# Relation sums begun inside the mixing stage, GRU weights and expert loads in shared rows, no GpSimd drain around the experts

**Trace summary.** How to read it: one execution, slowest core, us unless ns; L and a number is a source line. 1 busy time by engine, 2 the same in 40 slices (tenths; PEclk the granted TensorE clock), 3 DMA queues, 4 the chain that set the end, 5 groups by cost and what they waited for, 6 DMA issues and landing times. The chain is left out here.

```text
span 1848.4 us, 34449 instructions
## 1 busy us (share of the span) xinstructions
PE 1479.0 (80%) x8498; PEld 1034.4 (56%) x8499; DVE 874.4 (47%) x2506; ACT 481.4 (26%) x1231; POOL 336.8 (18%) x391
## 2 busy tenths in 40 slices
PE   4795999989998999939999504997998639999920
PEld 3674744475446655428998501444665618999820
DVE  6896822333233477752222174111788452222248
ACT  2563400031002211104444332000222404444421
POOL 3000300021001200014545300000000504555420
PEclk9755999999999999959999856998999559999965
DMA  3000321132113322213233273002221225332444
GB/s 117 0 0 19 112 66 51 46 109 82 51 45 93 104 84 87 77 56 104 92 112 114 62 242 112 23 26 100 67 69 43 97 92 177 113 113 91 131 120 129
DMA packets 134622, 158.41 MB, mean 86 GB/s; under 512 B 16929, under 2 KB 119698, under 8 KB 134258
## 3 DMA queue, kind: packets, MB, share of 16 engines
q1 hardware_dynamic: 122642, 125.59, 21.5%
q0 software_dynamic: 11840, 32.12, 5.7%
q10 hardware_dynamic: 96, 0.20, 0.0%
HBM read 103.12 MB, written 57.93 MB: 87 GB/s over the span
## 5 line engine op out<-in xcount | busy, mean ns | idle before, releaser
L876 PE MATMUL agg_ps<-parts,counts 128*128 128x512 f16 x1875 | 410.5, 380 | 8.7 <-PEq L653 8.0
L876 PEld LDWEIGHTS agg_ps<-parts,counts 128*128 (+1 forms) x1875 | 183.6, 98 | 227.6 <-issue 13.6
L1419 PE MATMUL experts_ps_h<-experts_xT,experts_up 128*128 128x128 f32 x1824 | 227.9, 279 | 14.6 <-issue 12.3
L1419 PEld LDWEIGHTS experts_ps_h<-experts_xT,experts_up 128*128 128x128 f32 x1824 | 222.9, 194 | 28.8 <-issue 20.6
L1427 PE MATMUL experts_ps_y<-experts_down,experts_hT 128*128 128x256 f32 x912 | 217.2, 381 | 0.3 <-ACT experts_hT L1444 0.2
L1444 ACT ACTIVATE experts_hT<-experts_ps_h,experts_b_col 128x128 f32<-128x128 f32 x456 | 165.5, 368 | 182.4 <-PE experts_ps_h L1419 157.3
L876 PE MATMUL agg_rel_ps<-parts_rel,counts 128*128 128x512 f16 x625 | 136.7, 382 | 91.4 <-PEq L1521 91.4
L1427 PEld LDWEIGHTS experts_ps_y<-experts_down,experts_hT 128*128 128x128 f32 x912 | 165.3, 191 | 19.1 <-ACT experts_hT L1444 1.1
L876 PEld LDWEIGHTS agg_rel_ps<-parts_rel,counts 128*128 (+1 forms) x625 | 61.4, 98 | 166.6 <-issue 94.0
L1382 POOL DMA_INDIRECT chosen<-experts_y,experts_row x116 | 114.6, 988 | 145.2 <-issue 106.7
L1371 POOL DMA_INDIRECT experts_fetched<-tokens,experts_index x120 | 116.1, 967 | 98.8 <-ACT experts_x L1448 43.2
(11 more groups left out here) (299 smaller groups left out, 1772.1 us busy)
## 6 DMA issues: line engine op xcount, KB each, us to landing
combine_y<-chosen SPq DMA_DIRECT2D x100, 128.0 KB, 2.2
own<-proj_own SPq DMA_DIRECT2D x75, 128.0 KB, 1.7
agg_own<-own SPq DMA_DIRECT2D x75, 128.0 KB, 2.1
experts_up<-in_L_ffn_w SPq DMA_DIRECT2D x16, 512.0 KB, 4.1
experts_down<-in_L_ffn_w SPq DMA_DIRECT2D x16, 512.0 KB, 5.2
h<-agg_out SPq DMA_DIRECT2D x50, 128.0 KB, 1.7
proj_h<-h SPq DMA_DIRECT2D x50, 128.0 KB, 2.0
experts_up<-in_L_ffn_W SPq DMA_DIRECT2D x8, 512.0 KB, 4.1
```

Of the source, the lines that this page charges most:

```text
L876: last = nc.tensor.matmul(ps[b][:], cst.counts[:, s, bass.ds(t * P, P)], parts[:, s, :], start=s == 0, stop=s == NT - 1)
L1419: last = nc.tensor.matmul(ps_h[c][:, 0:P], up[b][:, i, c * P:(c + 1) * P], xT[:, i, :], start=i == 0, stop=i == KD - 1)
```

**Old kernel.**

| what | value |
|---|---|
| time, median of 3 runs | 1849.55 us (1849.21 to 1850.64) |
| the profiled execution | 1850.25 us, its span 1848.4 us |
| TensorE busy over the span | 1479.0 us (80%) |
| VectorE, ScalarE, GpSimd busy | 874.4, 481.4, 336.8 us |
| first mixing stage (`combine0_`), first load to last write of `parts_rel` | 1059.87 to 1133.93 us |
| relation sums (`agg_rel_`), first matmul to the last eviction's end | 1134.2 to 1271.9 us |
| granted TensorE clock from 1134 to 1138 us, and from 1138 to 1142 us | 0.56, then 1.00 |
| store of a tile of sums to DRAM, from issue to landing | 1.7 us (median of 25) |
| last GpSimd transfer issued by the second experts, and the first load of the stage behind them | 1774.37 and 1778.64 us |

**Reference program.**

```python
def _L0_ffn_ref(x, ...):
    ...
    for e in range(E):
        h = jax.nn.gelu(jnp.einsum('bsd,dh->bsh', xn, W1[e]) + b1[e], approximate=False)
        y_e = jnp.einsum('bsh,hd->bsd', h, W2[e]) + b2[e]
        y = y + y_e * w_full[..., e, None]
    return y

def _L1_gnn_ref(h, relvectors, w_ih, w_hh, b_ih, b_hh, edge_src, edge_dst, edge_rel):
    msg = h[edge_src] + relvectors[edge_rel]
    red = jax.ops.segment_sum(msg, edge_dst, num_segments=h.shape[0])
    return _gru_cell(red, h, w_ih, w_hh, b_ih, b_hh)

def reference(x, src, dst, edge_type_16, ...):
    x = x + _L0_gnn_ref(_layernorm(x, axis=-1), ...)
    x = x + _L0_ffn_ref(_layernorm(x, axis=-1)[None], ...)[0]
    x = x + _L1_gnn_ref(_layernorm(x, axis=-1), ...)
    x = x + _L1_ffn_ref(_layernorm(x, axis=-1)[None], ...)[0]
    return x
```

**Modification.** The mixing stage and the relation sums become one block, `relate`. As soon as both halves of a source tile are written, TensorE adds that source to targets 0 to 7, which hold all eight PSUM banks; with the last source these eight sums are complete, and VectorE and the queue take them out one after the other through two buffers. Targets 8 to 24 are summed as before, in two banks; target 8 waits until seven of the first eight are out. The 1.5 MB of GRU weights are loaded once the mixing has ended, into rows that stay allocated for the whole kernel and that before serve the GraphSAGE layers, three of the experts' four weight buffers and the mixing. The blocks of `route` and `run_experts`, in both mixtures, end without GpSimd's drain. In the last `combine`, which is now a function for the final stage alone, the load of gamma goes out behind the first tile's loads and not ahead of them.

```diff
@@ -1132,7 +1127,7 @@
-        with nc.Block() as block:
+        with nc.Block(no_gpsimd_drain=True) as block:
...
-def open_experts(ctx, nc, cst, tag, experts, w1, w2, b1, buffers):
+def open_experts(ctx, nc, cst, tag, experts, w1, w2, b1, buffers, shelf=()):
...
-    weights.up = [sb(f"up{b}", [P, KD, HID]) for b in range(buffers)]
-    weights.down = [sb(f"down{b}", [P, KH, D]) for b in range(buffers)]
+    homes = list(shelf) + [sb(f"rows{b}", [P, KH * D])[:] for b in range(2 * buffers - len(shelf))]
+    weights.up = [homes[2 * b].rearrange("p (k h) -> p k h", k=KD) for b in range(buffers)]
+    weights.down = [homes[2 * b + 1].rearrange("p (k d) -> p k d", k=KH) for b in range(buffers)]
...
-        with nc.Block() as block:
+        with nc.Block(no_gpsimd_drain=True) as block:
...
+def relate(nc, ins, cst, dr, plan, parts, w_rows):
+    rels = slice(REL_ROW, REL_ROW + N_REL)
+    HEAD = 8
...
+        B = 4
+        y = [[w_rows[:, c, b, :] for c in range(2)] for b in range(B)]
+        x = [w_rows[:, b // 2, B + b % 2, :] for b in range(B)]
+        ps = [ctx.enter_context(nc.psum_tensor(tag + f"ps{b}", [P, 2 * D], F32)) for b in range(HEAD)]
...
+        def sums_loop(engine, step):
+            for t in range(HEAD):
+                step(t, t // 2, t % 2, t)
+            with engine.Fori(HEAD // 2, NT // 2) as k:
+                for b in range(2):
+                    step(k * 2 + b, k, b, b)
+            step(NT - 1, NT // 2, 0, 0)
...
+                def store_sums(t, k, b, bank):
+                    sp.wait_ge(red_ready, t + 1)
+                    sp.dma_start(dr.red[rows(t), :], out[b][:]).then_inc(red_stored[b], 16)
...
+                store_normed(NT - 1, NT - 1)
+                load_gru_rows(sp, ins, cst, w_rows)
+                sums_loop(sp, store_sums)
...
+                def source(s):
+                    for d in range(HEAD):
+                        last = nc.tensor.matmul(ps[d][:], cst.counts[:, bass.ds(s, 1), d * P:(d + 1) * P].rearrange("p a d -> p (a d)"),
+                                                tile_of(parts, s), start=at_start(s), stop=isinstance(s, int) and s == NT - 1)
+                        if isinstance(s, int) and s == NT - 1:
+                            last.then_inc(summed, 1)
+                pe.wait_ge(lo_ready, 1)
+                source(0)
+                with pe.Fori(1, NT - 1) as s:
+                    pe.wait_ge(lo_ready, s + 1)
+                    source(s)
+                pe.wait_ge(lo_ready, NT)
+                pe.wait_ge(rels_ready, 1)
+                source(NT - 1)
+                def step(t, k, b, bank):
+                    if isinstance(t, int) and t < HEAD:
+                        return
+                    pe.wait_ge(red_ready, t - 1)
+                    for s in range(NT):
+                        last = nc.tensor.matmul(ps[bank][:], cst.counts[:, s, bass.ds(t * P, P)], parts[:, s, :],
+                                                start=s == 0, stop=s == NT - 1)
+                    last.then_inc(summed, 1)
+                sums_loop(pe, step)
...
+                def keep_sums(t, k, b, bank):
+                    dve.wait_ge(summed, t + 1)
+                    if early(t - 2):
+                        dve.wait_ge(stored[b], 16 * uses(b))
+                    else:
+                        dve.wait_ge(red_stored[b], k * 16)
+                    nc.vector.tensor_copy(mixed[b][:], ps[bank][:, 0:D])
+                    dve.drain()
+                    nc.vector.scalar_tensor_tensor(out[b][:], ps[bank][:, D:2 * D], 1.0 / LO_SCALE, mixed[b][:], ALU.mult,
+                                                   ALU.add).then_inc(red_ready, 1)
+                dve.drain()
+                sums_loop(dve, keep_sums)
...
+def load_gru_rows(sp, ins, cst, w_rows):
+    for i, n in enumerate(("L1_gnn_w_ih", "L1_gnn_w_hh")):
+        sp.dma_start(w_rows[:, i], ins[n].rearrange("(g p) d -> p g d", p=P)).then_inc(cst.gru_rows_loaded, 16)
...
-                for i, n in enumerate(("L1_gnn_w_ih", "L1_gnn_w_hh")):
-                    sp.dma_start(w_rows[:, i], ins[n].rearrange("(g p) d -> p g d", p=P)).then_inc(w_loaded, 16)
...
-                pe.wait_ge(w_loaded, 32)
+                pe.wait_ge(cst.gru_rows_loaded, 32)
...
+        w_rows = sb("gru_rows", [P, 2, 3 * KD, D])
...
+                cst.layer_weights = w_rows[:, 0, 0:2 * KD, :].rearrange("p (k c) d -> p k (c d)", k=KD)
+                cst.layer_bias = w_rows[:, 0, 2 * KD, :]
+                cst.layer_rows = [w_rows[:, 1, i, :] for i in range(3 * KD)]
...
-                                           ins["L0_ffn_b1"], 2)
+                                           ins["L0_ffn_b1"], 2, shelf=[
+                                               w_rows[:].rearrange("p i c d -> p (i c d)")[:, i * KH * D:(i + 1) * KH * D]
+                                               for i in range(3)])
...
+                cst.gru_rows_loaded = cst.semaphores.stage("gru_rows_")("loaded")
                 with nc.sbuf_tensor("parts_rel", [P, NT, 2 * D], F16) as parts:
-                    combine(nc, cst, dr, "combine0_", plan, source=dr.x1, target=dr.x2, parts=parts, normed_out=dr.hn,
-                            relvectors=ins["L1_gnn_relvectors"])
-                    aggregate(nc, ins, cst, dr, "agg_rel_", parts, dr.red, relations=True)
+                    relate(nc, ins, cst, dr, plan, parts, w_rows)
-        gru(nc, ins, cst, dr, dr.red, dr.hn, dr.x2, x3, stats3)
+        gru(nc, ins, cst, dr, w_rows, dr.red, dr.hn, dr.x2, x3, stats3)
```

More of the change, by code:

```diff
@@ L657, in load @@
                 def load(t, b):
-                    sp.dma_start(h[b][:], source[rows(t), :]).then_inc(h_loaded[b], 16)
+                    sp.dma_start(h[b], source[rows(t), :]).then_inc(h_loaded[b], 16)
                 def step(k, b):
@@ L794, in aggregate @@
         sem = cst.semaphores.stage(tag)
-        own, total, out = pair("own", [P, D]), pair("total", [P, D]), pair("out", [P, D])
+        own, total, out = cst.layer_rows[0:2], pair("total", [P, D]), pair("out", [P, D])
         ps = bank("ps", [P, 2 * D])
@@ L801, in aggregate @@
             E, router, router_bias, gamma, beta, logit = mixture
-            before, inner, xn = pair("before", [P, D]), pair("inner", [P, D]), pair("xn", [P, D])
+            before, inner, xn = cst.layer_rows[2:4], pair("inner", [P, D]), pair("xn", [P, D])
             xT = pair("xT", [P, KD, P])
             stats = [pair("outer_stats", [P, 10]), pair("inner_stats", [P, 10])]
-            weights, bias, scale, shift = sb("router", [P, KD, E]), sb("bias", [P, E]), sb("gamma", [P, D]), sb("beta", [P, D])
+            weights, bias, scale, shift = sb("router", [P, KD, E]), sb("bias", [P, E]), *cst.layer_rows[4:6]
             ps_t, ps_l = bank("ps_t", [P, KD, P]), bank("ps_l", [P, BANK])
@@ L819, in load @@
                 def load(t, b):
-                    sp.dma_start(own[b][:], dr.own[rows(t), :]).then_inc(loaded[b], 16)
+                    sp.dma_start(own[b], dr.own[rows(t), :]).then_inc(loaded[b], 16)
                     if residual is not None:
-                        sp.dma_start(before[b][:], residual[rows(t), :]).then_inc(loaded[b], 16)
+                        sp.dma_start(before[b], residual[rows(t), :]).then_inc(loaded[b], 16)
                 def store_tokens(u, b):
@@ L829, in step @@
                     t = k * 2 + b
-                    sp.wait_ge(taken if relations else ready, t + 1)
+                    sp.wait_ge(ready, t + 1)
                     sp.dma_start(target[rows(t), :], out[b][:]).then_inc(stored[b], 16)
-                    if not relations and not past(t + 2):
+                    if not past(t + 2):
                         load(t + 2, b)
@@ L835, in step @@
                         store_tokens(t - 1, 1 - b)
-                if not relations:
-                    load(0, 0)
-                    load(1, 1)
+                load(0, 0)
+                load(1, 1)
                 if next_layer is not None:
@@ L946, in step @@
                     dve.wait_ge(loaded[b], (k + 1) * (16 * per_tile))
-                    last = nc.vector.scalar_tensor_tensor(out[b][:], total[b][:], cst.inv_deg[:, bass.ds(t, 1)], own[b][:],
+                    last = nc.vector.scalar_tensor_tensor(out[b][:], total[b][:], cst.inv_deg[:, bass.ds(t, 1)], own[b],
                                                           ALU.mult, ALU.add)
@@ L954, in step @@
                         dve.drain()
-                        last = nc.vector.tensor_tensor(out[b][:], out[b][:], before[b][:], ALU.add)
+                        last = nc.vector.tensor_tensor(out[b][:], out[b][:], before[b], ALU.add)
                     last.then_inc(ready, 1)
@@ L1485, in _ @@
                 dve.sem_inc(x_ready, 1)
-def combine(nc, cst, dr, tag, plan, source=None, target=None, parts=None, normed_out=None, relvectors=None, tokens=None,
-            base=None, gamma=None, output=None):
-    final = output is not None
```

(142 more changed lines are left out.)

119 lines of the change are left out of this document (51 added, 68 removed).

**Outcome.** Change in run time: -2.6%.

The changed kernel takes 1803.55 us (median of 4, 1799.52 to 1804.24) where the kernel before takes 1849.57 us: the ratio is 0.9744, with a 95% interval of 0.9731 to 0.9756. The profiled execution took 1803.43 us, its span 1801.7 us, 46.7 us less than before.

What follows compares the result with a forecast made beforehand. It took the kernel to be held by mixing and sums running one after the other on different engines; gains of 33.7 + 8 + 2 + 6.5 = about 50 us gave 1800 us, 8 in 10 between 1789 and 1812.

Steps and rivals of the forecast that it cites:

- The main cause: Relation sums: 200 of 625 matmuls, 43.7 us, move under the mixing; only the last source, about 2 us, sticks out.
- The 0.218 us for one matmul: Relation sums: one of the 625 matmuls costs 136.68 / 625 = 0.218 us at full clock.
- The clock in the mixing: Mixing: TensorE falls behind, regains full clock; the opposite case, also after the eviction gap, would end near 1910 us.
- The new gap: Target 8 waits for seven evictions, about 9.3 us, so TensorE stands for about 8 us.
- the sums: Mixing and relation sums: net gain of 43.7 - 2 - 8 = 33.7 us.
- The drain: Behind the first experts: GpSimd's 11.07 us silence shrinks without the drain, gaining 8 us.
- the three other block ends: Remaining block ends that lose GpSimd's drain: 2 us more gained in all.
- the gap behind the second experts: Behind the second experts: about 3.3 us of GpSimd silence, the comparison for the 11.07 us behind the first.
- The GRU's start: GRU's first matmul waits 7.1 us after the issue of its weights; loading them early gives 6.5 us.

**Why the prediction was right, and where its terms were off.**

The forecast was 1800 us, in a range of 1789 to 1812; measured were 1803.55 us.

**The main cause.** The kernel is faster because 200 of the 625 matmuls of the relation sums now run in a stage in which TensorE stood still. With everything else kept and only this overlap undone, the kernel took 1842.87 us, 39.3 more. The mixing does not notice: 74.05 us before, 73.99 after. The forecast had 43.7 us for these matmuls, less 2 for those of the last source tile, which can only start when the mixing has ended: 41.7. Measured are 41.2 us (the stretch from the last source to the last sum is 148.6 us without the overlap and 107.4 with it). That the two are so close is in part luck: run on their own, the 200 matmuls began at the half clock and took 46.2 us, and the gap behind them was 2.5 us shorter than in the changed kernel. The 0.218 us for one matmul, which the forecast called its cost at the full clock, was the mean of a stretch that began at 0.56 of it; at a granted clock of 1.00 one costs 0.216 us, and the 200 cost 43.1 and not 43.7.

**The clock in the mixing.** The forecast feared that TensorE, idle for a third of each source, would stay at half speed, and held it unlikely: it expected TensorE to fall behind at the half clock, so to become busy, and to get the full clock back. The trace shows that. The rows are the mixing, the eviction, and the GRU's first large matmuls; each has its length, the busy time of TensorE, of its weight loads, VectorE, ScalarE and GpSimd, and at the end the granted clock, the busy share of the DMA engines and GB/s:

```profile
1067.00:1125.00 58.00, 43.05 (x185) 17.65 (x183) 47.26 (x148) 23.10 (x68) 0.00 (x0) 1.00 0.72 220
1127.00:1137.00 10.00, 0.00 (x0) 0.00 (x0) 4.18 (x12) 0.00 (x0) 0.00 (x0) 0.72 0.45 151
1242.00:1248.00 6.00, 6.00 (x14) 3.27 (x14) 0.00 (x0) 1.17 (x2) 0.00 (x0) 0.54 0.29 98
```

From 1067 to 1125 us the granted clock was 1.00 with TensorE busy for 43.05 of 58 us. Before that TensorE had stood idle for 20.6 us, and from 1063 to 1067 us, with its first matmul at 1063.4, the mean was 0.55 and it was busy for 3.64 of the 4 us, so it ran nearly all of this at 1.2 GHz and without a rest; from there to the eviction it ran at 2.4 GHz. Behind the eviction, at the lower level, the weight loads of one matmul and the next started 0.43 us apart (1137.53, 1137.96, 1138.38); at the full clock 417 matmuls took 90.00 us, 0.216 us each. The Trainium skill, page "TensorE: Matmul & The Clock Gate", section "Wait — 56ns, not 53.3ns?", has 426.7 ns and about 215.7 ns from start to start for 512 columns; the trace agrees with both.

**The new gap.** The forecast counted 8 us in which TensorE waits for seven evictions. Measured: 10.32 us. This step was mis-sized, and for a reason that the forecast did not have: the queue had just been given 1.5 MB of GRU weights, and the first store of a sum landed 4.2 us after its issue and not 1.7, so that the third eviction, whose buffer this store empties, waited 3.47 us for it:

```profile
1122.35 0.44 SPq L1823 DMA_DIRECT2D gru_rows<-in_L_gnn_w_ih  x1
...
1122.83 0.58 SPq L1823 DMA_DIRECT2D gru_rows<-in_L_gnn_w_hh  x1
...
1126.30 11.89 SPq L1548 DMA_DIRECT2D red<-relate_out  x8
...
1130.58 0.42 DVE L1699 COPY relate_mixed<-relate_ps 128x256 f32<-128x256 f32 x1 [3.47 <-DMA red<-relate_out]
```

With the weights loaded behind these stores the wait was 7.8 us, as forecast, and the kernel took 1800.18 us. Most of the gap comes from a condition stricter than it need be: with target 8 waiting for the one bank it takes, and target 9 for its own, TensorE waited 2.32 us and the kernel took 1791.2 us. The stretch of the sums is 30.5 us shorter than before, where the forecast had 33.7; 2.3 of these 3.2 us are the longer gap.

**The drain.** The forecast read the 11.07 us of silence behind the first experts as GpSimd's drain, and counted 8 us for it and 2 us for the three other block ends whose drain is gone. The first was near: 9.1 us, and with the drains put back the gap returns to 11.07 us. The second was too low. All four drains together cost 15.1 us (1818.61 against 1803.55), so the other three are worth about 6. Between the traces of the kernel before and of the changed one 1.7 us lie at the first routing, 2.8 at the second, and 1.3 at the end of the second experts. At a routing's end only part of the drain is gained: behind the second one the next stage now begins with GpSimd's last issue, where with the drain it began 4.4 us behind it, but its first copy of the experts' rows then waits 3.27 us for GpSimd. The forecast took the gap behind the second experts, 3.3 us from the end of GpSimd's last issue to the next stage, for what a block's end costs anyway; it held a drain too, and is 2.0 us without one.

**The GRU's start.** The forecast took the 7.1 us wait for the weights as a gain of 6.5 us. Here its step failed: the first sum of gates comes only 2.4 us sooner after the block's start (16.50 and not 18.88 us). It read which wait ended last and not which would be next. Next were the rows of the first tile, issued after two bias loads of 384 KB, and TensorE stood idle until they landed, 3.07 us:

```profile
1234.48 0.35 SPq L1873 DMA_DIRECT2D gru_bias<-in_L_gnn_b_ih  x1
...
1234.88 0.42 SPq L1873 DMA_DIRECT2D gru_bias<-in_L_gnn_b_hh  x1
...
1241.81 2.15 PE L1904 MATMUL gru_ps_t<-ident,gru_x 128*128 128x128 f32 x8 [3.07 <-DMA gru_before<-x]
...
1243.75 5.46 PE L1916 MATMUL gru_ps_g<-gru_wT,gru_xT 128*128 128x512 f32 x8
```

After this pause the granted clock was 0.54 from 1242 to 1248 us, and the first eight large matmuls took 5.46 us where they take 3.70 at the full clock. With the biases issued behind the first six row loads the first sum of gates came 11.6 us after the start, the kernel took 1797.66 us, 5.9 less (about 1 us of it is not the edit's: the kernel before, measured beside it, was 1.1 us faster too), and both effects were gone. The Trainium skill, page "DMA: Bandwidth & Descriptors", section "Queues, rings and completion order", says that each DMA engine takes a ring's descriptors in order; by that rule a small load queued behind a large one waits for it, and both misses of the forecast agree: the store behind the weights (4.2 us and not 1.7) and the rows behind the biases (TensorE got them 5.5 us after the last of their three issues, where such a load lands in 2.1 us in the median). The runs show that what is issued ahead delays these transfers; whether by its place in the queue or by taking the DMA engines (busy for 0.99 of the time from 1126 to 1130 us) they do not tell apart.

**The sum.** Forecast, for the sums, the drain behind the first experts, the other three drains and the GRU's start: 33.7 + 8 + 2 + 6.5 = about 50 us. Measured, in the same order: 30.5 + 9.1 + about 6 + 2.4 = 48, of which the GraphSAGE layers ahead, 1.7 us slower in the profiled execution, take back some. The edits give much the same account: 39.3 us for the overlap and 15.1 for the drains, by the medians, with 2.4 for the GRU's start and less 10.7 for the gap that the kernel without the overlap still has, by the traces, make 46.1, and the medians differ by 46.0; executions of one kernel lie further apart than this 0.1. So the total was right partly because two terms that were too high (the sums by 3.2, the GRU by 4.1) met one that was too low (the drains by about 5). What is not settled is the 1.7 us by which the GraphSAGE layers ended later: in the five edited kernels, which share that part with the changed one, they ended between 791.1 and 794.8 us, so most of it is spread between executions, and no run here isolates the new place of their buffers.

**What to carry to other kernels.**

An engine that stands still in a stage can be given the next stage's work source by source, if the sums can wait in PSUM; what it costs comes at the end, when all sums are ready at once, so let the next work wait only for the one bank it takes. When a load is moved away from a start, look for what stands next in the same queue, and what it now collides with at its new place. A gap at a block's end that no instruction fills can be a drain; one run with it put back prices it.

**What the runs showed of the hardware that was not expected.**

GpSimd's drain at the end of a block costs very different times: about 9.1 us behind the first experts, with 11.07 us of silence in two different kernels, and 1.3 us behind the second experts, whose last instructions on GpSimd are the same; the runs do not show why.

TensorE kept a granted clock of 1.00 for 58 us with pauses of 0.74 us in the mean between the groups of eight matmuls (14.8 us in 20 pauses), and it had 1.00 behind the pause of 2.32 us in the kernel in which target 8 waits for its own bank alone. It lost the full clock in the pauses of 10.32 us (0.50 in the 4 us behind) and 3.07 us, the latter after a stretch that it had begun at the half clock itself.
